# Norm modulation of a transformer block: one VectorE step in place of a VectorE multiply and a GpSimd add

**Profiler page.** One profiled execution on the slowest core, in us unless ns is written; L12 is line 12 of the kernel. 1 busy time (PEld: TensorE's weight loads), 2 busy tenths in 40 slices (PEclk: granted clock), 3 DMA queues, 4 the chain that ended last, 5 costly groups with the idle time before them and its releaser, 6 DMA issues.

```text
span 738.4 us, 20421 instructions
## 1 busy us (share of the span) xinstructions
PE 701.5 (95%) x8518; PEld 657.2 (89%) x8518; DVE 438.9 (59%) x855; ACT 309.1 (42%) x537; POOL 231.2 (31%) x325
## 2 busy tenths in 40 slices
PE   6999999999999999999999999999999999999997
PEld 5888888998989899898998989899898999989996
DVE  5575828467392764928457392764928457393754
ACT  3564524335253452534335253452525335253442
POOL 1033325042341413325042341423325142341422
PEclk9999999999999999999999999999999999999999
DMA  8631040322203122041322213223031321303101
GB/s 278 167 102 31 29 129 29 114 71 79 77 28 123 62 101 83 28 128 28 114 71 71 86 28 114 71 94 89 30 125 32 114 71 62 95 28 114 59 2 44
DMA packets 50306, 59.07 MB, mean 80 GB/s; under 512 B 7024, under 2 KB 44848, under 8 KB 50288
## 3 DMA queue, kind: packets, MB, share of 16 engines
q1 hardware_dynamic: 50288, 58.81, 25.1%
HBM read 39.79 MB, written 19.01 MB: 80 GB/s over the span
## 4 chain that ended last, share of the span: by engine, by line
DVE 36%; PE 30%; DMA 12%; POOL 8%; issue 8%; SPq 3%; ACT 2%; DVEq 0%; POOLq 0%
PE dense L336 24%; DMA probs_t<-turned_rows 5%; DMA turned_rows<-xn 5%; PE att L336 5%; DVE row_sum L806 4%; DVE h_lo L854 4%; DVE row_max L795 4%; DVE g_hi L868 3%; DVE stats L811 3%; DVE probs L800 3%; POOL x L1140 3%; POOL o_buf L1138 3%; DVE xn L883 3%; SPq L258 2%; DVE att_lo L891 2%
## 5 line engine op out<-in xcount | busy, mean ns | idle before, releaser
L336 PE MATMUL dense<-h_hi,wqkv_hi 128*128 128x256 f32 x512 | 147.9, 289 | 14.7 <-DVE h_lo L854 13.6
L336 PE MATMUL dense<-h_lo,wqkv_hi 128*128 128x256 f32 x512 | 145.4, 284 | 0.0
L336 PE MATMUL dense<-h_hi,wqkv_lo 128*128 128x256 f32 x512 | 145.3, 284 | 0.0
L891 DVE TENSOR_TENSOR att_lo<-att,att_hi 128x512 fp32r<-128x512 f32 x64 | 41.4, 686 | 136.7 <-ACT att_hi L619 136.7
L619 ACT ACTIVATE qk<-dense 128x512 f32<-128x512 f32 x128 | 76.3, 597 | 99.8 <-PE dense L336 99.8
L336 PEld LDWEIGHTS dense<-h_hi,wqkv_hi 128*128 128x128 f32 x512 | 98.6, 193 | 18.3 <-issue 16.9
L1138 POOL TENSOR_TENSOR y_buf<-y_buf,gate 128x256 f32<-128x256 f32 x31 | 22.8, 737 | 257.5 <-DVE y_buf L896 257.5
L336 PEld LDWEIGHTS dense<-h_lo,wqkv_hi 128*128 128x128 f32 x512 | 98.8, 193 | 0.0
L336 PEld LDWEIGHTS dense<-h_hi,wqkv_lo 128*128 128x128 f32 x512 | 98.7, 193 | 0.0
L619 ACT ACTIVATE att_hi<-att 128x512 fp32r<-128x512 f32 x64 | 35.0, 596 | 124.3 <-PE att L336 124.3
L1124 POOL TENSOR_TENSOR probs<-probs,row_inv 128x512 f32<-128x512 f32 x64 | 68.5, 1090 | 58.0 <-DVE row_inv L808 58.0
(11 more groups left out here) (98 smaller groups left out, 1614.3 us busy)
## 6 DMA issues: line engine op xcount, KB each, us to landing
probs_t<-turned_rows SPq DMA_DIRECT2D x112, 128.0 KB, 2.8
gate<-gate_rows SPq DMA_DIRECT2D x64, 128.0 KB, 3.0
turned_rows<-xn SPq DMA_DIRECT2D x14, 512.0 KB, 2.6
turned_rows<-probs SPq DMA_DIRECT2D x14, 512.0 KB, 3.5
x_ln<-in_x_dram SPq DMA_DIRECT2D x16, 256.0 KB, 2.8
x_res<-in_x_dram SPq DMA_DIRECT2D x16, 256.0 KB, 2.7
out_dram<-y_buf SPq DMA_DIRECT2D x15, 256.0 KB, 2.2
gelu<-in_L_cond_W_dram SPq DMA_DIRECT2D x5, 256.0 KB, 2.6
```

Source lines behind the costliest of these rows:

```text
L336: return nc.tensor.matmul(ps, a, b, start=start, stop=stop)
L891: nc.vector.tensor_tensor(att_lo[:, t, :, cols], av_ps[b][:, :].rearrange("p (i q) -> p i q", i=PAIRS), att_hi[:, t, :, cols].bitcast(F32) ...
```

**Starting point.**

| | before |
|---|---|
| median time of 3 runs | 741.96 us (740.33 to 743.0) |
| profiled execution, its own time | 740.17 us |
| span of its trace | 738.4 us, 20421 instructions |
| TensorE matmul busy | 701.5 us (95%) |
| VectorE busy | 438.9 us (59%), 855 instructions |
| ScalarE busy | 309.1 us (42%) |
| GpSimd busy | 231.2 us (31%), 325 instructions |
| granted TensorE clock | 1.00 of full speed |

**Computes.**

```python
mod = silu(c) @ W_mod + b_mod                  # c: (64, 1, 256)
sh_msa, sc_msa, g_msa, sh_mlp, sc_mlp, g_mlp = split(mod, 6, axis=-1)
_modulate(x, shift, scale) = x * (1.0 + scale) + shift
x = x + g_msa * attention(_modulate(layernorm(x), sh_msa, sc_msa), W_qkv, W_out, b_out)
x = x + g_mlp * ff(_modulate(layernorm(x), sh_mlp, sc_mlp), W1, b1, W2, b2)
```

**Modification.** VectorE no longer multiplies the whole 128x512 block by a broadcast tensor. For each of 2 feature chunks and 4 sequences it issues one `tensor_scalar` over 64 columns, which multiplies by the scale and adds the shift, both given as one value per partition: 8 instructions in a loop step for each norm (4 for each tile in the last step) where there was 1. In the loop both per-partition values are slices at a position that depends on the loop register. GpSimd's shifts and the semaphores `scaled1` and `scaled2` go; `h1_made` and `h2_made` are now signalled by VectorE's last instruction of the group, and PE waits for them where it waited for `scaled1` and `scaled2`.

```diff
@@ -180,7 +180,7 @@
         h1_hi_made, h2_hi_made = sem("h1_hi_made"), sem("h2_hi_made")
 
         max_made, sub_made, sum_made, inv_made = sems("max_made", 2), sems("sub_made", 4), sems("sum_made", 2), sems("inv_made", 2)
-        scaled1, scaled2, h1_lo_made, h2_lo_made = sem("scaled1"), sem("scaled2"), sem("h1_lo_made"), sem("h2_lo_made")
+        h1_lo_made, h2_lo_made = sem("h1_lo_made"), sem("h2_lo_made")
         stats1_made, stats2_made = sems("stats1_made", 2), sems("stats2_made", 2)
         mv1_made, mv2_made, xn1_made, xn2_made = sem("mv1_made"), sems("mv2_made", 2), sems("xn1_made", 2), sems("xn2_made", 2)
         g_hi_made, g_lo_made, att_lo_made = sems("g_hi_made", 4), sems("g_lo_made", 4), sems("att_lo_made", 4)
@@ -376,11 +376,11 @@
 
             def rows1_transposed(nxt):
                 transposed(xn1, BANK["ln1t"], xn1_made, ln1t_done, nxt)
-                drained[BANK["ln1t"]] = (scaled1, nxt.made)
+                drained[BANK["ln1t"]] = (h1_made, nxt.made)
 
             def rows2_transposed(prev):
                 transposed(xn2, BANK["ln2t"], xn2_made, ln2t_done, prev)
-                drained[BANK["ln2t"]] = (scaled2, prev.made)
+                drained[BANK["ln2t"]] = (h2_made, prev.made)
 
             def ff1(u, prev, banks=BANK, h2_parts=0):
                 bank = banks[f"ff1_{u}"]
...
@@ -829,24 +829,25 @@
                 for t in range(TILES):
                     normalise(x_ln, t, mv1, rstd1, xn1, xn1_made)
 
-            def scale(bank, section, h, done, made, d, count, tiles=range(TILES)):
+            def modulate(bank, sc, sh, h, done, made, d, count, tiles=range(TILES)):
 
                 dve.wait_ge(done, count)
-                n, cols = 2 * len(tiles), slice(tiles[0] * P, (tiles[-1] + 1) * P)
-                at_b = slice(d * NB + 2 * tiles[0], d * NB + 2 * tiles[0] + n) if isinstance(d, int) else bass.ds(d * NB, NB)
-                nc.vector.tensor_tensor(h[:, :, cols].rearrange("p c (b k) -> p c b k", b=n),
-                                        dense[bank][:, :, cols].rearrange("p c (b k) -> p c b k", b=n),
-                                        mod_t[:, section, :, at_b].unsqueeze(3).to_broadcast([P, DC, n, SEQ]),
-                                        ALU.mult).then_inc(made, 1)
-
-            def scale1(d, nxt):
-                scale(BANK["ln1t"], SC1, h1, ln1t_done, scaled1, d, nxt.made)
-
-            def scale2(d, prev):
-                scale(BANK["ln2t"], SC2, h2, ln2t_done, scaled2, d, prev.made)
-
-            def scale_last(t, this):
-                scale(END_BANK["ln2t"], SC2, h2, ln2t_done, scaled2, STEPS - 1, this.made + t, range(t, t + 1))
+                for c in range(DC):
+                    for b in range(2 * tiles[0], 2 * tiles[-1] + 2):
+                        at_b = slice(d * NB + b, d * NB + b + 1) if isinstance(d, int) else bass.ds(d * NB + b, 1)
+                        cols = slice(b * SEQ, (b + 1) * SEQ)
+                        last = nc.vector.tensor_scalar(h[:, c, cols], dense[bank][:, c, cols], mod_t[:, sc, c, at_b], mod_t[:, sh, c, at_b],
+                                                       ALU.mult, ALU.add)
+                last.then_inc(made, 1)
+
+            def modulate1(d, nxt):
+                modulate(BANK["ln1t"], SC1, SH1, h1, ln1t_done, h1_made, d, nxt.made)
+
+            def modulate2(d, prev):
+                modulate(BANK["ln2t"], SC2, SH2, h2, ln2t_done, h2_made, d, prev.made)
+
+            def modulate_last(t, this):
+                modulate(END_BANK["ln2t"], SC2, SH2, h2, ln2t_done, h2_made, STEPS - 1, this.made + t, range(t, t + 1))
 
             def low_part(lo, src, hi, hi_made, made, count, cols=slice(0, TOK)):
 
...
@@ -970,7 +971,7 @@
                 maxima(0, 1, this)
                 subtract(0, 1, this)
                 sums(0, 0, this)
-                scale2(dve.snap(s - 1), prev)
+                modulate2(dve.snap(s - 1), prev)
                 ln1_stats(nxt, loads)
                 maxima(1, 0, this)
                 subtract(1, 0, this)
@@ -978,7 +979,7 @@
                 h2_low(prev)
                 maxima(1, 1, this)
                 subtract(1, 1, this)
-                scale1(dve.snap(s + 1), nxt)
+                modulate1(dve.snap(s + 1), nxt)
                 sums(0, 1, this)
                 sums(1, 0, this)
                 sums(1, 1, this)
...
@@ -1079,7 +1080,7 @@
             modulation(SH1, 0, av_ps[0][:, 0:DC * BATCH])
 
             dve.wait_ge(mod_made, 2)
-            scale1(0, first)
+            modulate1(0, first)
             split_low(0)
             h1_low(first)
             split_low(1)
@@ -1124,14 +1125,6 @@
                 nc.gpsimd.tensor_tensor(e, e, row_inv[:, t, half, :].unsqueeze(2).to_broadcast([P, 2 * HP, SEQ]),
                                         ALU.mult).then_inc(norm_made[2 * t + half], 1)
 
-            def shift(section, h, scaled, made, d, count, tiles=range(TILES)):
-                pool.wait_ge(scaled, count)
-                n, cols = 2 * len(tiles), slice(tiles[0] * P, (tiles[-1] + 1) * P)
-                at_b = slice(d * NB + 2 * tiles[0], d * NB + 2 * tiles[0] + n) if isinstance(d, int) else bass.ds(d * NB, NB)
-                hv = h[:, :, cols].rearrange("p c (b k) -> p c b k", b=n)
-                nc.gpsimd.tensor_tensor(hv, hv, mod_t[:, section, :, at_b].unsqueeze(3).to_broadcast([P, DC, n, SEQ]),
-                                        ALU.add).then_inc(made, 1)
-
             def gated_sum(t, buf, biased, gate, gated, addend, dst, made, turn):
 
                 pool.wait_ge(biased[t], turn.made)
@@ -1144,19 +1137,12 @@
 
             def attention_sum(t, turn, rows=x2):
                 gated_sum(t, o_buf, o_biased, gate1, o_gated, x_res, rows, x2_made, turn)
-
-            def shift1(d, nxt):
-                shift(SH1, h1, scaled1, h1_made, d, nxt.made)
-
-            def shift2(d, prev):
-                shift(SH2, h2, scaled2, h2_made, d, prev.made)
 
             def first_step():
                 _, this, nxt = turns(pool, 0)
                 count_halves(pool, 0, this)
                 normalise_probs(0, 0, this)
                 normalise_probs(0, 1, this)
-                shift1(1, nxt)
                 normalise_probs(1, 0, this)
                 normalise_probs(1, 1, this)
                 pool.wait_ge(gate1_in, 32)
@@ -1170,9 +1156,7 @@
                 count_halves(pool, s, this)
                 ln2_root(1, prev)
                 normalise_probs(0, 0, this)
-                shift2(pool.snap(s - 1), prev)
                 ln1_root(nxt)
-                shift1(pool.snap(s + 1), nxt)
                 normalise_probs(0, 1, this)
                 normalise_probs(1, 0, this)
                 normalise_probs(1, 1, this)
@@ -1190,7 +1174,6 @@
                 count_halves(pool, STEPS - 1, this)
                 ln2_root(1, prev)
                 normalise_probs(0, 0, this)
-                shift2(STEPS - 2, prev)
                 normalise_probs(0, 1, this)
                 normalise_probs(1, 0, this)
                 normalise_probs(1, 1, this)
@@ -1199,8 +1182,6 @@
                 attention_sum(0, this, x2_last)
                 for t in range(TILES):
                     ln2_root(t, this)
-                for t in range(TILES):
-                    shift(SH2, h2, scaled2, h2_made, STEPS - 1, this.made + t, range(t, t + 1))
                 pool.wait_ge(gate2_in, 32 * (STEPS - 1))
                 for t in range(TILES):
                     mlp_sum(t, prev)
@@ -1215,8 +1196,6 @@
                                     base=0, pattern=[[-1, P]], channel_multiplier=1).then_inc(ident_made, 1)
             first = Turn(1, 0)
             ln1_root(first)
-            pool.wait_ge(mod_made, 2)
-            shift1(0, first)
             ln1_root(Turn(2, 1))
 
             pool.wait_ge(rstd1_made, 2)
```

More of the change, by code:

```diff
@@ L562, in last_step @@
                 transposed(xn2, END_BANK["ln2t"], xn2_made, ln2t_done, this, range(0, 1))
-                drained[END_BANK["ln2t"]] = (scaled2, this.made)
+                drained[END_BANK["ln2t"]] = (h2_made, this.made)
                 ff2(1, prev, LAST_BANK, range(0, 2))
                 transposed(xn2, END_BANK["ln2t"], xn2_made, ln2t_done, this, range(1, 2))
-                drained[END_BANK["ln2t"]] = (scaled2, this.made + 1)
+                drained[END_BANK["ln2t"]] = (h2_made, this.made + 1)
                 ff2(1, prev, LAST_BANK, range(2, 4))
@@ L936, in first_step @@
                 sums(0, 1, this)
-                scale1(1, nxt)
+                modulate1(1, nxt)
                 maxima(1, 0, this)
@@ L1015, in last_step @@
                 sums(0, 0, this)
-                scale2(STEPS - 2, prev)
+                modulate2(STEPS - 2, prev)
                 sums(0, 1, this)
@@ L1042, in last_step @@
                 mlp_biased(0, prev, 16 * (STEPS - 1), LAST_BANK)
-                scale_last(0, this)
+                modulate_last(0, this)
                 ln2_rows(1, this, x2_last)
```

(2 more changed lines are left out.)

**After the run.** Change in run time: +5.2%.

| | before | after |
|---|---|---|
| median time | 741.25 us (4 runs, 740.33 to 743.0) | 780.41 us (4 runs, 780.01 to 780.64) |
| ratio after / before | | 1.0525, 95% interval 1.0502 to 1.0547 |
| span of the trace | 738.4 us | 778.2 us |

The kernel became 39 us slower. The head of the page of the kernel after: busy time, share of the span and instructions of each engine.

A forecast was written before the change was run, and what follows sets the result against it. VectorE's work ahead of the next step's low part was taken as the bound; 2 x 0.68 - 0.37 = 0.99 us a step, 14 us over fourteen, less about 1 us in first and last steps, gave 754 us, range 746 to 774.

The forecast's parts named there:

- What bounds the kernel: Loop step: VectorE's gapless work ahead of the next first norm's low part sets the end; TensorE idles about 0.93 us.
- The price of one small instruction: Each norm's 64-column instructions: 0.13 us each from columns and fixed part, taken as 0.16 us; 0.68 us more a norm.
- the prediction's own sum for a loop step: Loop step: two norms' added time less GpSimd's return, 2 x 0.68 - 0.37 = 0.99 us; fourteen steps grow by 14 us.
- The addresses: Two loop-register addresses per small instruction: if up to 0.12 us is the address, pitch could reach 0.24 us.
- The upper end of the range: Whole kernel: 774 us; with addresses, instruction pitch could reach 0.24 us and the norm 1.3 us more.
- What comes back from GpSimd: Loop step: without the shift, GpSimd's three normalisations follow VectorE's sum, starting some 0.37 us earlier.
- First and last step: Outside the fourteen loop steps: shift lies on the path and addresses are constant, so about 1 us is given back.
- The strongest other side: TensorE's wait hangs on GpSimd's 3.23 us block, which ends earlier without the shift: 738 us; chance of faster 0.06.

**Why the prediction had the direction right and the size wrong.**

**The main cause.** The kernel went from 741 to 780 us because the eight `tensor_scalar` of a norm (a group), each with two per-partition values, take 2.03 us where one full-width multiply took 0.60 us, at a place of the loop step where VectorE has no gap and TensorE waits for it. Of the 2.03 us, 0.98 us go with the sixteen per-partition values: with constants in their place the group took 1.05 us and the kernel 747.8 us, so 33 of the 39 us come from these values. The other 6 us are what is left when each instruction costs no more than its columns and 0.07 us. What in the engine takes the time for such a value was not separated.

**What bounds the kernel: right.** The prediction held that VectorE's work ahead of the next step's low part sets when TensorE can go on, and that GpSimd's shift stands beside it. Six forms of the work without that shift, in which VectorE's two groups of a loop step took together 0.85 to 2.84 us longer than before, made the loop step 0.47 to 2.59 us longer, in that order. With the shift done by VectorE in a second full-width instruction the kernel took 765.8 us, 15 us less than with the change, though GpSimd had no shift there either. TensorE's busy time hardly moved (701.5 to 706.2 us); its waits for VectorE went from 0.93 us in a step to 1.55 + 0.35 + 1.65 us. That the first norm of the step pushes TensorE's transposes (the 1.55 us) was not named, but is part of the same delay.

**The price of one small instruction: the step that failed.** The prediction took a fixed 0.067 us and 1.04 ns a column from two `tensor_tensor` on 128x128 (0.49 us for both), which gives 0.13 us for 64 columns, and 0.16 us with an allowance for addresses. Measured: 0.254 us, of which 0.067 us are the columns and 0.187 us fixed. The 0.13 us is right for a `tensor_tensor` or a `tensor_scalar` with constants (0.13 us measured for both), and it was carried over to an instruction with two per-partition values. Each such value costs 0.06 us more: 0.13, 0.19 and 0.25 us for none, one and two. With 1.42 us more a norm instead of 0.68, the prediction's own sum for a loop step (twice that, less 0.37 us that come back from GpSimd) reads 2 x 1.42 - 0.37 = 2.47 us, 34.6 us for fourteen steps; the loop grew by 36.15 us.

**The row that could have told.** The trace before holds a `tensor_scalar` with two per-partition values: the normalisation of rows, 128x256, from SBUF to SBUF, two in 0.73 us, the second 0.32 us behind the first. Read at one column in 1.04 ns it leaves 0.05 us fixed and looks harmless; read at two columns in that time, it leaves 0.19 us fixed, which is what the change met eight times. With constants in place of its two values the same instruction followed after 0.20 to 0.21 us, less than the 0.27 us that one column in 1.04 ns would take, so the second reading holds. The Trainium skill, "VectorE: DVE Perf Modes", section "Mode 2×_2P — use both read ports for one tensor", says that an fp32 `tensor_scalar` from SBUF to SBUF passes two results a cycle, that a `tensor_tensor` cannot, and that a PSUM source rules it out; this case's traces agree, with about 0.14 us for 256 columns from SBUF (an estimate, with 0.07 us taken off as fixed) and 0.067 us for 64 from PSUM.

**The addresses: no cost here.** The upper end of the range was built on two addresses from the loop register per instruction. The group took 2.03 us in the first step, where positions are constants, and 2.02 to 2.03 us in the loop. The upper end covered for the wrong item, and at 774 us it did not reach far enough for the 780 us.

**What comes back from GpSimd: nearly right.** GpSimd's three softmax normalisations were to follow VectorE 0.37 us sooner. They begin 461.30 - 460.31 = 0.99 us after the group's end, before the change 436.44 - 435.16 = 1.28 us after it: 0.29 us. The low part still runs beside them for 1.52 us, as before; it starts 463.55 - 460.31 = 3.24 us after the group's end instead of 438.69 - 435.16 = 3.53 us, because the cast ahead of it, also beside the normalisations, takes 0.92 us instead of 1.20 us. The cast in the kernel before:

```profile
437.57 1.20 DVE L868 CAST g_hi<-gelu 128x512 fp32r<-128x512 f32 x1
```

The Trainium skill, "SBUF — State Buffer", section "🔬 SBUF: two separate sides", says that of a VectorE instruction with two SBUF inputs and a GpSimd instruction that reads SBUF, the one that starts first holds a shared port pair for its whole length and the other waits; the trace agrees, since the low part takes 1.52 us beside the normalisations and 0.68 us where GpSimd is idle.

**First and last step: wrong sign.** They were to give back about 1 us, as the shift lay on the path there. The part ahead of the loop took 1.8 us more and the part behind it 1.9 us more. In the last step the chain shows the shift gone and its time more than spent: from the end of `y_buf` to TensorE's next products it was 722.39 - 718.67 = 3.72 us before and is 762.24 - 757.66 = 4.58 us after. The chain of the kernel after in that place:

```profile
757.66 1.01 DVE h L839 x4
758.67 0.83 DVE xn L819
759.50 0.14 issue
759.64 0.42 PE dense L374 x2
...
760.09 1.11 DVE h L839 x4
...
761.22 0.43 ACT h_hi L623
...
761.67 0.44 DVE h_lo L855
```

Two groups of four, 2.1 us together, stand in it; the second cannot begin before the first and the row normalisation behind it are done. Ahead of the loop, most of the 1.8 us is the clock of TensorE in the profiled execution. From 45.0 to 48.4 us the granted clock was 0.52 of full speed in the kernel after, close to the lower level of 1.2 GHz, and 1.00 in the same stretch before. TensorE had stood idle for 1.56 and 0.82 us just ahead of it, 0.78 and 0.68 us before the change. Its first product and its fourteenth there, after and then before the change:

```profile
45.68 0.55 PE L336 MATMUL dense<-h_hi,wqkv_hi 128*128 128x256 f32 x1 [0.82 <-DVE h_lo L855]
...
48.58 0.28 PE L336 MATMUL dense<-h_lo,wqkv_hi 128*128 128x256 f32 x1
```

```profile
45.15 0.36 PE L336 MATMUL dense<-h_hi,wqkv_hi 128*128 128x256 f32 x1 [0.68 <-DVE h_lo L854]
...
46.78 0.28 PE L336 MATMUL dense<-h_lo,wqkv_hi 128*128 128x256 f32 x1
```

They start 0.53 us later than before, and the first thirteen take 48.58 - 45.68 = 2.90 us, where they took 46.78 - 45.15 = 1.63 us before. The later start and the 1.27 us of the lower clock make up the 1.8 us in this trace. The clock does not explain the kernel's time: two of the four executions show a mean granted clock of 1.000 and took 780.64 and 780.30 us.

**The strongest other side: did not happen.** TensorE's wait would hang on GpSimd's 3.23 us block, and that block would end earlier with the shift gone, for 738 us. The block starts from VectorE's sum of the softmax, so it moved back with VectorE: it begins 0.99 us after the end of VectorE's group in the kernel with the change, in the one with constants and in the one with four instructions of 128 columns.

**What to carry to other kernels.**

Removing work from an engine off the path gains little when the replacement gives the engine on the path more: here GpSimd had 33 us less to do and the kernel took 39 us more. Price a replacement by rows of the same operation with the same kinds of operands (source memory, per-partition values or not), and check a row of one size against a second before splitting it into a fixed and a column part. A per-partition value has its price once an instruction, so it weighs most in short ones: at 64 columns two of them (0.12 us) cost more than the columns themselves (0.067 us).

**What the runs showed of the hardware.**

- VectorE, fp32, 64 columns from PSUM, from one start to the next: 0.13 us with constants or a broadcast `tensor_tensor`, 0.19 us with one per-partition value, 0.25 us with two. Two values cost the same 0.12 us on an SBUF source of 256 columns.
- An address taken from the loop register was hidden in a row of instructions with no wait between them (2.03 us a group with and without). Behind a wait it may not be: in the form with two full-width instructions, the second of which waits for the first, the second started 0.82 to 0.85 us after the first in the loop, and 11.99 - 11.27 = 0.72 us after it in the first step, where the address is a constant. No run changed the address alone.
- TensorE's granted clock was 0.52 from 45.0 to 48.4 us of the profiled execution with the change, behind waits of 1.56 and 0.82 us, and thirteen products took 2.90 instead of 1.63 us.
